# Padding the rows of two TensorE operands in an FFN: input halves by 24 floats, down weights by 8 floats

## What was changed

Each of the four rows of X1 and X2 gets 24 unused floats (96 bytes) at its end, and each of the eleven rows of V1 and V2 gets 8 (32 bytes). A new tile of 8 floats lies between X1 and X2. Everything placed behind V1 moves. All reads and writes leave the added floats out, so each instruction has the shape that it had; the order, the number of instructions and the semaphores are unchanged.

```diff
+    X_SKEW, V_SKEW = 24, 8
...
-            at_end = (NCH * 2 * D - 2 * DC * D - NMOD * D - D - DC * TOK)
+            at_end = (NCH * 2 * (D + V_SKEW) - 2 * DC * D - NMOD * D - D - DC * TOK)
...
-        V1 = sb("dn_w1", [P, NCH, D], F32R)
-        V2 = sb("dn_w2", [P, NCH, D], F32R)
+        V1 = sb("dn_w1", [P, NCH, D + V_SKEW], F32R)
+        V2 = sb("dn_w2", [P, NCH, D + V_SKEW], F32R)
...
-        X1 = sb("ffn_x1", [P, DC, TOK], F32R)
-        X2 = sb("ffn_x2", [P, DC, TOK], F32R)
+        X1 = sb("ffn_x1", [P, DC, TOK + X_SKEW], F32R)
+        sb("skew", [P, 8], F32)
+        X2 = sb("ffn_x2", [P, DC, TOK + X_SKEW], F32R)
...
-                nc.scalar.activation(X1[:, c_, :], chan[:, c_, :], ACT.Copy).then_inc(S_["x1_ok"], 1)
+                nc.scalar.activation(X1[:, c_, 0:TOK], chan[:, c_, :], ACT.Copy).then_inc(S_["x1_ok"], 1)
...
-                nc.vector.tensor_tensor(X2[:, c_, :], chan[:, c_, :], X1[:, c_, :].bitcast(F32),
+                nc.vector.tensor_tensor(X2[:, c_, 0:TOK], chan[:, c_, :], X1[:, c_, 0:TOK].bitcast(F32),
...
-                        nc.tensor.matmul(dst[:, :], w[:, k, col:col + P], X1[:, k, :],
+                        nc.tensor.matmul(dst[:, :], w[:, k, col:col + P], X1[:, k, 0:TOK],
...
-                    ins = nc.tensor.matmul(dst[:, :], W1[:, k, col:col + P], X2[:, k, :],
+                    ins = nc.tensor.matmul(dst[:, :], W1[:, k, col:col + P], X2[:, k, 0:TOK],
...
-                        nc.tensor.matmul(yps[s][:, :], H1[:, i % 2, P * s:P * (s + 1)], v[:, i, :],
+                        nc.tensor.matmul(yps[s][:, :], H1[:, i % 2, P * s:P * (s + 1)], v[:, i, 0:D],
...
-                    ins = nc.tensor.matmul(yps[s][:, :], H2[:, P * s:P * (s + 1)], V1[:, i, :],
+                    ins = nc.tensor.matmul(yps[s][:, :], H2[:, P * s:P * (s + 1)], V1[:, i, 0:D],
```

## The computation

```python
w_gu = dequant_fp4(gate_up_packed, gate_up_scales, 128)   # [2816, 512]
w_down = dequant_fp4(down_packed, down_scales, 128)       # [512, 1408]
h = layernorm(x) * (1 + cb) + sb
gate, up = split(einsum('bsh,oh->bso', h, w_gu), 1408)
y = einsum('bsi,hi->bsh', silu(gate) * up, w_down)
x = x + gb * y / sqrt(mean(y * y) + 1e-6)
```

## The kernel as it stood

| what | us |
|---|---|
| median of 3 runs | 1937.93 (1936.44 to 1940.31) |
| span of the profiled execution | 1935.8 |
| TensorE matmul busy (PE) | 1818.0 (94%), 8060 matmuls |
| TensorE weight load busy (PEld) | 1430.3 (74%) |
| VectorE / ScalarE / GpSimd busy | 909.3 / 577.5 / 561.0 |

### Its profile

How to read it: one execution, slowest core, us unless ns; L and a number is a source line. 1 busy time by engine, 2 the same in 40 slices (tenths; PEclk the granted TensorE clock), 3 DMA queues, 4 the chain that set the end, 5 groups by cost and what they waited for, 6 DMA issues and landing times.

```text
span 1935.8 us, 23582 instructions
## 1 busy us (share of the span) xinstructions
PE 1818.0 (94%) x8060; PEld 1430.3 (74%) x8060; DVE 909.3 (47%) x1511; ACT 577.5 (30%) x1242; POOL 561.0 (29%) x721
## 2 busy tenths in 40 slices
PE   6873999999999999999999999999999999999997
PEld 2332778788787777878787787878788778888886
DVE  3666454453545445354455435445453535353511
ACT  3441414133241413324141332414133313131311
POOL 2242323233132323314232321423232132222222
PEclk8995999999999999999999999999999999999999
DMA  8422121222202222121211312121221111111110
GB/s 201 137 103 67 35 83 60 76 66 68 75 33 71 78 76 66 60 77 38 93 50 55 101 44 84 40 93 50 76 69 63 55 60 55 55 55 55 55 45 22
DMA packets 71768, 132.84 MB, mean 69 GB/s; under 512 B 14936, under 2 KB 15448, under 8 KB 69600
## 3 DMA queue, kind: packets, MB, share of 16 engines
q1 hardware_dynamic: 69920, 128.16, 20.6%
q10 hardware_dynamic: 1728, 3.15, 0.6%
HBM read 80.94 MB, written 50.34 MB: 68 GB/s over the span
## 4 chain that ended last, share of the span: by engine, by line
PE 73%; DVE 9%; issue 6%; DMA 4%; ACT 2%; SPq 2%; POOL 2%; DVEq 0%; POOLq 0%; ACTq 0%
PE gate_ps L1234 14%; PE up_ps L1234 14%; PE y_ps L1251 13%; PE gate_ps L1239 7%; PE up_ps L1239 7%; PE y_ps L1255 7%; DMA chan<-ug_scratch 3%; PE bank L1183 3%; DVE two L900 2%; PE bank L1205 2%; PE bank L1188 1%; PE bank L1174 1%; DVE chan L904 1%; PE bank L1212 1%; PE bank L1166 1%
## 5 line engine op out<-in xcount | busy, mean ns | idle before, releaser
L535 POOL TENSOR_TENSOR h<-silu_up,h 128x512 fp32r<-128x512 f32 x176 | 229.6, 1304 | 1103.7 <-PE y_ps L1255 1010.1
L1234 PE MATMUL gate_ps<-ffn_x,gu_w 128*128 128x512 f32 x1408 | 370.5, 406 | 25.3 <-DVE silu_up L965 17.5
L1251 PE MATMUL y_ps<-dn_w,h 128*128 128x512 f32 x1408 | 359.0, 397 | 0.0
L1234 PE MATMUL up_ps<-ffn_x,gu_w 128*128 128x512 f32 x1408 | 357.1, 395 | 0.0
L1234 PEld LDWEIGHTS gate_ps<-ffn_x,gu_w 128*128 128x128 f32 x1408 | 262.0, 191 | 88.5 <-DVE silu_up L965 22.4
L1234 PEld LDWEIGHTS up_ps<-ffn_x,gu_w 128*128 128x128 f32 x1408 | 264.2, 188 | 64.8
L1251 PEld LDWEIGHTS y_ps<-dn_w,h 128*128 128x128 f32 x1408 | 258.4, 188 | 51.4
L675 ACT ACTIVATE h<-silu_up 128x512 fp32r<-128x512 f32 x176 | 111.3, 632 | 608.5 <-DVE silu_up L971 608.5
L965 DVE SCALAR_TENSOR_TENSOR silu_up<-gate_ps,silu_up 128x512 f32<-128x512 f32 x176 | 121.0, 688 | 256.8 <-ACT silu_up L666 255.5
L666 ACT ACTIVATE silu_up<-gate_ps 128x512 f32<-128x512 f32 x176 | 105.2, 598 | 385.1 <-PE gate_ps L1239 374.1
L971 DVE SCALAR_TENSOR_TENSOR silu_up<-up_ps,silu_up 128x512 f32<-128x512 f32 x176 | 121.6, 691 | 165.2 <-PE up_ps L1239 163.6
(11 more groups left out here) (116 smaller groups left out, 1804.1 us busy)
## 6 DMA issues: line engine op xcount, KB each, us to landing
ug_scratch<-ugo SPq DMA_DIRECT2D x64, 256.0 KB, 2.5
chan<-ug_scratch SPq DMA_DIRECT2D x16, 1024.0 KB, 6.6
xb<-in_L_attn_u_dram SPq DMA_DIRECT2D x64, 256.0 KB, 3.1
xnew_scratch<-xb SPq DMA_DIRECT2D x64, 256.0 KB, 2.8
rows<-in_L_attn_u_dram SPq DMA_DIRECT2D x52, 256.0 KB, 3.8
xb<-xnew_scratch SPq DMA_DIRECT2D x32, 256.0 KB, 2.6
two<-xnew_scratch SPq DMA_DIRECT2D x32, 256.0 KB, 2.8
out_dram<-xb SPq DMA_DIRECT2D x32, 256.0 KB, 2.0
```

The source lines that it names most:

```text
L535: nc.gpsimd.tensor_tensor(H2[:, :], S[:, i % 2, :], H1[:, i % 2, :].bitcast(F32), ALU.subtract).then_inc(S_["h2_ok"], 1)
L1234: nc.tensor.matmul(dst[:, :], w[:, k, col:col + P], X1[:, k, :], start=(k == 0 and w is W1), stop=False)
L1251: nc.tensor.matmul(yps[s][:, :], H1[:, i % 2, P * s:P * (s + 1)], v[:, i, :], start=(i == 0 and v is V1), stop=False)
```

## Forecast, written ahead of the run

TensorE was taken to bound the kernel. No change (1937 us) was weighed against address gains (1926 or about 1914 us) and, with less weight, a loss (1957 us), giving 1935 us, range 1910 to 1946.

## Measured

Run time stayed within half a per cent, up by 0.23%.

The changed kernel took 1943.01 us (median of 14 runs, 1936.47 to 1947.72), the kernel before 1938.82 us (14 runs on the same occasion). The ratio is 1.0023 (95% interval 1.0012 to 1.0034): slower by 0.23%, some 4.5 us.

A forecast was written before the change was run, and what follows sets the result against it.

The forecast's parts named there:

- the PSUM side: FFN matmuls: gate's one bank against down's changing banks may explain 3 to 6 ns; then nothing moves, 1937 us.
- the addresses: FFN matmuls: operand placement may set the pitch; gate and up at 228 ns give about 1914 us, half as much 1926.
- Equal weight loads: Gate and down: loads take 188 and 187 ns; a load slowed by the streaming operand would show a difference.
- the sum: PSUM side: 1937 us; addresses: 4224 gate and up matmuls x 5.5 ns = 23 us gained, about 1914; half: 1926.
- The prediction's rival, a loss: All FFN matmuls: padded rows start at less even addresses, 6336 x 3 ns = 19 us, 1957 us; chance of slower 0.17.

## Looking back

### Why the prediction was wrong

**The main cause.** The padding took the down projection out of the fastest placement that any run here showed for it. Before, the weights of each down matmul (a hidden half) and the row that streams past them (a down weight row) began at the same address modulo 512 bytes, and the matmuls started 228.6 ns apart (the pitch). After, the distances between the two addresses differ from row to row, and the matmuls start 232.0 ns apart: 2112 x 3.4 ns = 7.1 us. Padding the rows of the down weights alone, with everything behind them put back, gave 232.3 ns and a ratio of 1.0033 (1.0017 to 1.0049). The smaller terms are near the scatter of single executions (down's pitch differed by up to 0.7 ns where its placement had not changed): gate won 0.75 ns x 2112 = 1.6 us and up nothing. The gate weights of the attention part had moved along, which took the 192 matmuls with the low half of its input from 232.2 to 226.9 ns (1.0 us) and the 384 with the high half from 231.8 to 230.2 ns (0.6 us). 7.1 - 1.6 - 1.0 - 0.6 = 3.9 us; measured were 4.5 us (2.3 to 6.6 by the interval).

**That TensorE bounds the kernel and that the change acts through addresses alone was right.** The time even fell inside the stated range of 1910 to 1946 us, but on the other side of no change: 1935 us was a small gain, the measurement a small loss. In a stretch where TensorE never stops at its full granted clock it did 901 matmuls before, 898 after.

**The step that failed first: the PSUM side was taken for the likelier cause of the pitch, the addresses for the weaker one.** The prediction saw gate at 233 ns and down's quickest matmuls at 228, and leaned to gate's single PSUM bank as the reason. Moving only the gate and up weights by 288 bytes brought gate and up to 227.8 and 226.8 ns with the same single bank, and 1918.86 us (ratio 0.9909, 0.9887 to 0.9932). Moving only the hidden halves by 480 bytes (the attention's gate weights moved along) brought down to 233.1 ns with the same change of banks, and a ratio of 1.0025 (1.0010 to 1.0040). So placement alone moves each pitch to the other's.

**The evidence that it rested on does not bear on the question.** Equal weight loads, 188 and 187 ns, were read as a sign that addresses don't matter, since a load slowed by the streaming operand would show a difference. Where down's pitch had risen to 233.1 ns the profile still gave 188 ns for a load. The cost lies in the time between starts, not in the recorded length of a load: the pitch of the same matmul changes by 4.5 to 6.7 ns with the relative place of its two operands. The page "TensorE: Matmul & The Clock Gate" of the Trainium skill, section "Step-by-step: what each phase is for", says that the engine has two independent read ports and that loading the next weights takes no read bandwidth from the running matmul. By that the relative place of the two should not matter, and in this case's runs it does; whether they contend for a read, no run here shows.

**The step that turned the forecast the wrong way: the sum let addresses bring gains in gate and up and set nothing against them for down.** It asked what gate and up win if addresses matter, 23 us at the most, and gave that more weight than a loss, which came only as a rival. It did not ask which of the groups already had the good distance. That was down, and its loss of 7.1 us is the largest term of the outcome. What padding the input rows gave was small: with the input rows alone padded the ratio was 1.0001 (0.9988 to 1.0014), because single matmuls of up spread from 228 to 240 ns about the same mean.

**The prediction's rival, a loss, was right in direction, wrong in mechanism and size.** It put 3 ns on all 6336 matmuls for rows that start at less even addresses. Only the 2112 of down paid, 3.4 ns each, and no address by itself explains it: moving only the gate and up weights made gate and up faster, with the input rows where they were; padding only the down weight rows made down slower, with the hidden halves where they were.

What stays open is the rule behind it. Where the distance modulo 512 was the same from one matmul to the next, 0 gave 227 to 229 ns, 256 gave 227 in the attention part, and 288 either way and 32 gave 233. Where distances change from matmul to matmul, a matmul's own distance does not fix its pitch: with only the input rows padded, up's matmuls at distance 64 took 227.6 ns at one place of the sequence and 233 at another, and the attention's high half, at 256 and 0 by turns in the changed kernel, took 230.2 ns. By which remainder the distance counts, how neighbouring matmuls enter, and what in the memory or the engine makes it so, no run here shows.

### What to carry to other kernels

Where TensorE never stops, compare the start-to-start time of matmuls of one shape between groups: a steady difference of a few nanoseconds can be where weights and moving rows lie relative to each other, and a filler tile in front of one operand tests it without changing an instruction. Before padding or reordering tiles, list the distance of weights to moving rows for every product, also of those that are only moved along, and keep the distances of the fastest group. A constant distance of 0 gave the lowest mean pitch of the FFN's products here: moving two weight tiles by 288 bytes to reach it won 0.9%, padding rows so that down lost it cost 0.2%. A constant distance as such is no gain: at 288 gate took 233.2 ns, with varied distances 232.4.

### What was not expected of the hardware

With 512 moving columns at the full granted clock the mean pitch of a matmul was 227 ns or 233 ns depending on the distance of its operands' addresses, with no row of the profile naming a wait. The start times of single matmuls show that at one constant distance the pitches settle into a pattern: 227 ns for nearly every matmul of up at distance 0, and 233, 234, 231, 235 repeating at distance 288 in the kernel before.
